# Routing weights and scan rows by DMA, a multiplication on GpSimd, and the first stages of a layer by halves

## The chip, the cores and the metric

The kernel is one program on one NeuronCore of a Trainium2 chip, written engine by engine with explicit semaphores. TensorE (PE) multiplies matrices, VectorE (DVE), ScalarE (ACT) and GpSimd (POOL) work on tiles of 128 partitions, and SyncE (SP) issues nearly all DMAs. Each engine runs its own instruction list strictly in order. The metric is the device time of one launch in microseconds; lower is better.

## The reference

Two layers run over 2048 tokens of width 128, in float32:

```python
xn = layernorm(x)
x = x + attention(xn) + moe64(xn)     # 16 heads, local window of 64 and global keys; 64 experts of width 64, the best 6, and a shared one
xn = layernorm(x)
x = x + mamba(xn) + moe16(xn)         # two Mamba blocks; 16 experts of 128x128, the best 6

# moe64, every expert computed for every token, weighted by comb (0 where not chosen):
h = silu(xn @ eg[e].T) * (xn @ eu[e].T);  routed += comb[:, e] * (h @ ed[e].T)

# one Mamba block, 256 channels, 16 states per channel:
x_in, z = split(x @ in_w.T);  xc = silu(causal_conv4(x_in) + b)
dt, B, C = split(xc @ xp_w.T)                    # 64, 16, 16
dt = softplus(dt @ dtp_w.T + dtp_b)
h_t = exp(dt_t * A) * h_(t-1) + dt_t * B_t * xc_t;  y_t = sum over states of h_t * C_t
y = (y + xc * D) * silu(z);  x = rmsnorm(mlp(y @ out_w.T) + residual)
```

## The kernel before, in words

The tokens go in four chunks of 512. A chunk passes through attention and the 64-expert block ("tokens" work of layer 0), then through two Mamba blocks (blocks l = 0 and 1, "states" work) with the 16-expert block beside them. The states of chunk c run beside the attention and the experts of chunk c+1: `merged(c)` sorts two lists of steps by accumulated cost from the table `COST` and every engine's program runs its part of the steps in that order. So the list of each engine interleaves steps of both kinds, and a step that waits holds up what stands behind it on that engine. Chunk 0 has its attention and experts with no states beside them; the last chunk has its states with little beside them.

**Experts.** The 64 experts are 32 pairs, each one step (n = 1 to 32; n = 0 is the shared expert). On PE a step is three 128x128x512 float32 products, each shown as two passes (gate L645, up L647, and L630, the down projection of the step before, which sums into one PSUM bank) and a bfloat16 product L654, which spreads the two routing weights of each token over 64 partitions each. ACT takes tanh of the gate (L894). DVE has three multiplications of 128x512: (tanh+1)*gate (L1243), times up (L1252), times the spread weight (L1254); the last gives `hid` (stored in tile `prob`), which the next down projection reads. Expert weights come through a ring of 4.

**Scan.** A step of the scan is one of the 16 states, for 256 channels as two halves of 128. ACT computes the decays exp(dt*A): half 0 into PSUM bank `pm[:,0]` (L970), half 1 into the SBUF tile `dA` (L967). POOL computes the addend dBu = du*B for both halves in one 128x1024 instruction (L1560), with the row B of that state, which a DMA spreads over all partitions (`b_row`, ring of 4). DVE runs the recurrence, one TENSOR_TENSOR_SCAN for each half (L1409, L1412), copies out the last state (L1418), and multiplies the result of the state before by its row C (L1421), which PE has spread into PSUM (L760). PE sums the products over the states (L735). An addend for state i waits until the scans of state i-2 have left its buffer.

**Start of a Mamba block.** In order: input projection on PE (L708), copies to `xi` (ACT L810), convolution of four taps (DVE L1346, L1351), SiLU (ACT L929), projections to dt, B and C (PE L715, L718), a copy of the 64 rows of dt (ACT), the second dt projection (PE L726), softplus by Abs, Exp, Ln on ACT (L946 to L951) and five DVE operations (L1382 to L1392), du = dt*xc and the first addends on POOL (L1549, L1560), the first scan. Five DVE operations (L1359 to L1366) split B and C into bfloat16 parts for the spread; the B rows go to DRAM and come back.

## Time and profile before

| | us |
|---|---|
| median of 3 runs | 1703.91 (1699.72 to 1712.42) |
| the profiled execution's own time | 1696.91 |
| its span | 1695.1 |
| PE busy | 1256.8 (74%) |
| DVE busy | 1233.1 (73%) |
| ACT busy | 570.3 (34%) |
| POOL busy | 406.4 (24%) |
| mean granted TensorE clock | 0.799 of full speed |

The busy shares are averages over stages with different limits, so the stages are read one by one: a stretch of the timeline shows which instruction follows which without a gap, and the distance between two instructions of the same line is the period of that stage. The profiled execution stands 7.0 us below the median of the timed runs.

### The profile page before, as it was taken

To read this page: it belongs to the slowest core of one execution; us is meant where nothing else is said; L and a number is where in the kernel's file an instruction comes from. 1 tells how busy PE (TensorE), PEld (TensorE's weight loads), DVE (VectorE), ACT (ScalarE), POOL (GpSimd) and SP (SyncE) were. 2 spreads that over 40 slices of the span, in tenths; PEclk is the share of its full clock that TensorE was granted. 3 is DMA by queue.
4 is the path that set the end of the run, shared out by engine and by line. 5 is a ranking of instruction groups with operands and counts; after the bars stand their busy time and mean duration, and the time that the engine had idled before them with its cause. 6 is when DMAs were issued, how large, how long until landed. Compare 5 with 4: busy or idle time off the path is not lost.

```text
span 1695.1 us, 17217 instructions
## 1 busy us (share of the span) xinstructions
PE 1256.8 (74%) x5737; PEld 695.5 (41%) x5737; DVE 1233.1 (73%) x2016; ACT 570.3 (34%) x1253; POOL 406.4 (24%) x208
## 2 busy tenths in 40 slices
...
DMA packets 49273, 71.43 MB, mean 42 GB/s; under 512 B 7745, under 2 KB 29793, under 8 KB 49057
## 3 DMA queue, kind: packets, MB, share of 16 engines
...
## 4 chain that ended last, share of the span: by engine, by line
PE 45%; DVE 30%; issue 13%; ACT 5%; POOL 3%; DVEq 0%; POOLq 0%; ACTq 0%
DVE hs L1412 7%; DVE hs L1409 5%; PE pa L645 4%; PE pa L630 4%; PE pa L647 4%; PE pa L476 4%; PE pa L546 4%; PE pa L680 3%; PE pm L735 2%; PE pa L574 2%; DVE rot L1243 2%; POOL dBu L1560 2%; DVE yT L1351 2%; DVE rot L1252 2%; PE pm L708 2%
## 5 line engine op out<-in xcount | busy, mean ns | idle before, releaser
L1560 POOL TENSOR_TENSOR dBu<-du,b_row 128x1024 f32<-128x1024 f32 x128 | 318.4, 2487 | 196.2 <-DVE hs L1412 192.4
L970 ACT ACTIVATE pm<-dt,w_a_neg 128x512 f32<-128x512 f32 x128 | 88.4, 690 | 351.7 <-DVE hs L1409 351.4
L760 PE MATMUL pm<-bc_p,w_sel_bc 96*128 96x512 bf16 x128 | 59.4, 464 | 179.8 <-DVE hs L1421 176.0
L1412 DVE TENSOR_TENSOR_SCAN hs<-dA,state,dBu 128x512 f32<-128x512 f32 x128 | 179.3, 1401 | 0.0
L1409 DVE TENSOR_TENSOR_SCAN hs<-pm,state,dBu 128x512 f32<-128x512 f32 x128 | 163.3, 1276 | 21.8 <-POOL dBu L1560 21.8
L735 PE MATMUL pm<-w_ident,hs 128*128 128x128 f32 x1024 | 164.0, 314 | 0.0
L1421 DVE TENSOR_TENSOR hs<-hs,pm 128x1024 f32<-128x1024 f32 x128 | 156.3, 1221 | 5.8 <-PE pm L760 1.4
L735 PEld LDWEIGHTS pm<-w_ident,hs 128*128 128x128 f32 x1024 | 148.2, 165 | 25.9 <-issue 18.3
L894 ACT ACTIVATE rot<-pa 128x512 f32<-128x512 f32 x132 | 78.1, 592 | 218.5 <-PE pa L645 211.2
L1243 DVE SCALAR_TENSOR_TENSOR rot<-rot,pa 128x512 f32<-128x512 f32 x132 | 90.2, 683 | 69.5 <-ACT rot L894 69.3
L630 PE MATMUL pa<-prob,ring 128*128 128x512 f32 x256 | 131.1, 594 | 4.6 <-DVE prob L1254 4.6
L645 PE MATMUL pa<-xn1T,ring 128*128 128x512 f32 x256 | 131.1, 594 | 0.0
L647 PE MATMUL pa<-xn1T,ring 128*128 128x512 f32 x256 | 130.7, 592 | 0.0
L866 ACT ACTIVATE prob<-pa,neg_max 128x128 f32<-128x128 f32 x256 | 90.3, 367 | 102.8 <-DVE neg_max L1111 102.3
L1128 DVE COPY probT<-pa 128x512 f32<-128x512 f32 x80 | 55.0, 688 | 92.0 <-PE pa L476 91.8
L1531 POOL TENSOR_TENSOR mr<-ms,root 128x4 f32<-128x4 f32 x12 | 12.1, 1010 | 453.3 <-DVE ms L1446 453.3
L967 ACT ACTIVATE dA<-dt,w_a_neg 128x512 f32<-128x512 f32 x128 | 92.2, 720 | 82.7 <-DVE hs L1412 43.3
L760 PEld LDWEIGHTS pm<-bc_p,w_sel_bc 96*128 96x128 bf16 x128 | 13.1, 102 | 256.4 <-DVE hs L1421 243.2
L680 PE MATMUL pa<-probT,w_expert_w 128*128 128x512 f32 x128 | 80.9, 721 | 25.6 <-DVE probT L1338 25.6
L1252 DVE TENSOR_TENSOR rot<-rot,pa 128x512 f32<-128x512 f32 x128 | 87.9, 687 | 4.6 <-DVE rot L1243 0.2
L1254 DVE TENSOR_TENSOR prob<-rot,pa 128x512 f32<-128x512 f32 x128 | 87.9, 686 | 4.5
L546 PE MATMUL pa<-kT,qT 32*64 32x128 f32 x1024 | 88.9, 325 | 0.0
...
## 6 DMA issues: line engine op xcount, KB each, us to landing
b_row<-b_rows SPq DMA_DIRECT2D x128, 256.0 KB, 3.2
ring<-in_experts SPq DMA_DIRECT2D x128, 192.0 KB, 2.3
...
xin<-in_x SPq DMA_DIRECT2D x4, 256.0 KB, 2.9
...
out_y<-fin ACTq DMA_DIRECT2D x4, 256.0 KB, 2.2
...
```

Source lines behind the costliest of these rows:

```text
L546: last = pe.matmul(bank[half * WINDOW:(half + 1) * WINDOW, g * P:(g + 1) * P], qT[rows, g, q0:q0 + WINDOW], kT[rows, g, q0:q0 + P], start= ...
L630: pe.matmul(pa[:, 3, 0:N(c)], w, hid[:, n % 2, 0:N(c)], start=False, stop=(n == M - 1)).then_inc(moe_d.sem, 1)
L645: pe.matmul(pa[:, 0, 0:N(c)], expert(pair, 0), xT, start=True, stop=True).then_inc(moe_g.sem, 1)
L647: pe.matmul(pa[:, 1, 0:N(c)], expert(pair, 1), xT, start=True, stop=True)
L680: pe.matmul(pa[:, 3, 0:N(c)], expert_w[:, e, :], xw[:, e % 2, 0:N(c)], start=(e == 0), stop=(e == E1 - 1))\
L735: last = pe.matmul(pm[:, 2 + j, k * P:(k + 1) * P], hs[:, i % 3, j, k * P:(k + 1) * P], ident[:, :], is_transpose=True, start=(s == 0 and ...
L1243: dve.scalar_tensor_tensor(up[:, n % 2, 0:N(c)], gate_act[:, n % 2, 0:N(c)], 1.0, pa[:, 0, 0:N(c)], ALU.add, ALU.mult)\
L1252: dve.tensor_tensor(up[:, n % 2, 0:N(c)], up[:, n % 2, 0:N(c)], pa[:, 1, 0:N(c)], ALU.mult).then_inc(moe_up.sem, 1)
L1409: dve.tensor_tensor_scan(hs[:, i % 3, 0, 0:N(c)], pm[:, 0, 0:N(c)], dBu[:, i % 2, 0, 0:N(c)], state[:, l, 0, s:s + 1], ALU.mult, ALU.add). ...
L1412: dve.tensor_tensor_scan(hs[:, i % 3, 1, 0:N(c)], dA[:, i % 2, 1, 0:N(c)], dBu[:, i % 2, 1, 0:N(c)], state[:, l, 1, s:s + 1], ALU.mult, AL ...
L1421: dve.tensor_tensor(hs[:, i % 3, :, 0:N(c)], hs[:, i % 3, :, 0:N(c)], pm[:, 1, 0:N(c)].unsqueeze(1).to_broadcast([P, HALVES, N(c)]), ALU.m ...
L1560: alone(dbu_ok, c, i + 1, pool.tensor_tensor(dBu[:, i % 2, :, 0:N(c)], du[:, :, 0:N(c)], b_row[:, i % B_RING, 0:N(c)].unsqueeze(1).to_broa ...
```

## The change: routing weights, rows C, and halves

The routing weights are no longer split into three bfloat16 parts and spread by PE. They are transposed in float32 during the attention's turn 14, stored to DRAM, and for each pair two DMAs on SP's queue spread one row over 64 partitions each (`comb_row`, ring of 3). GpSimd multiplies the hidden values by them (L1554 of the changed kernel) in place of DVE. The gate projections alternate between PSUM banks 0 and 2, the down projection lags by two steps instead of one, and the ring of expert weights has 6 places.

The C rows are spread by DMA as the B rows are (`c_row`, ring of 4), so the product on PE goes, the multiplication by C (L1434) reads two SBUF tiles, and the PSUM bank that it leaves takes the decay of the second half. An addend also waits for the multiplication by C of three states before.

At the start of a Mamba block the input projection, copies, convolution, SiLU, softplus, du and the first addends go half by half; the two dt projections are folded into one 256x256 weight, computed once at the start of the program; the bfloat16 split of B and C goes; three of the softplus operations on DVE stand ahead of the Ln's end.

The core of the diff (the indentation that all lines share is left out):

```diff
-PER, RING = 1, 4
-B_RING = 4
+PER, RING = 1, 6
+COMB_RING = 3
+COMB_TURN = 14
+B_RING, C_RING = 4, 4
...
+def comb_load(c, pair):
+    if pair >= COMB_RING:
+        sp.wait_ge(moe_h.sem, moe_h.at(c, pair - COMB_RING + 1))
+    for e in range(2):
+        sp.dma_start(comb_row[e * INTER:(e + 1) * INTER, pair % COMB_RING, 0:N(c)],
+                     t["comb_rows"][c, 2 * pair + e, 0:N(c)].partition_broadcast(INTER)).then_inc(comb_in[pair % COMB_RING].sem, 16)
...
-        experts(c, n - 1 + RING)
+    if n >= 2 and n - 2 + COMB_RING < PAIRS:
+        comb_load(c, n - 2 + COMB_RING)
+    if n >= 3 and n - 3 + RING < LOADS:
+        experts(c, n - 3 + RING)
...
+def c_load(c, i):
+    l, s = divmod(i, DS)
+    if s < C_RING:
+        sp.wait_ge(dt_ok.sem, dt_ok.at(c, 2 * (l + 1)))
+    else:
+        sp.wait_ge(hc_ok.sem, hc_ok.at(c, i - C_RING + 1))
+    sp.dma_start(c_row[:, i % C_RING, 0:N(c)], t["bc_rows"][c * LAYERS + l, DS + s, 0:N(c)].partition_broadcast(P))\
+        .then_inc(c_in[i % C_RING].sem, 16)
...
-    pe.wait_ge(moe_s.sem, moe_s.at(c, n))
...
-    pe.matmul(pa[:, 0, 0:N(c)], expert(pair, 0), xT, start=True, stop=True).then_inc(moe_g.sem, 1)
+    pe.wait_ge(moe_s.sem, moe_s.at(c, n - 1))
+    pe.matmul(pa[:, gate_bank(n), 0:N(c)], expert(pair, 0), xT, start=True, stop=True).then_inc(moe_g.sem, 1)
     pe.wait_ge(moe_up.sem, moe_up.at(c, n))
-    pe.matmul(pa[:, 1, 0:N(c)], expert(pair, 1), xT, start=True, stop=True)
-    if n == 1:
-        pe.wait_ge(rt_ok.sem, rt_ok.at(c, 1))
-    else:
-        pe.wait_ge(moe_h.sem, moe_h.at(c, n - 1))
-
-    h, i = divmod(pair, PAIRS // 2)
-    pe.matmul(pa[:, 2, 0:N(c)], sel_moe[:, i * P:(i + 1) * P], combT[:, h, 0:N(c)], start=True, stop=True).then_inc(moe_u.sem, 1)
-    moe_down(c, n - 1)
+    pe.matmul(pa[:, 1, 0:N(c)], expert(pair, 1), xT, start=True, stop=True).then_inc(moe_u.sem, 1)
+    if n >= 2:
+        moe_down(c, n - 2)
     if n == M - 1:
+        moe_down(c, n - 1)
         moe_down(c, n)
...
-    last.then_inc(dt_ps.sem, 1)
+        pe.wait_ge(cv_ok.sem, cv_ok.at(c, 2 * l + j + 1))
+        for m in range(HALVES):
+            last = pe.matmul(pm[:, m, 0:N(c)], dt_w[:, l, j, m * P:(m + 1) * P], xc[:, j, 0:N(c)],
+                             start=(j == 0), stop=(j == 1))
+            if j:
+                last.then_inc(dt_ps.sem, 1)
+        last = pe.matmul(pm[0:2 * DS, 2, 0:N(c)], xp_bc[:, l, j, :], xc[:, j, 0:N(c)],
+                         start=(j == 0), stop=(j == 1))
+    last.then_inc(bc_ps.sem, 1)
...
-    if s:
-        pe.wait_ge(hc_ok.sem, hc_ok.at(c, i - 1))
-        spread(c, 1, DS + s - 1, c_ps)
+    if s == 2:
+        pe.wait_ge(bc_src_ok.sem, bc_src_ok.at(c, l + 1))
     if s >= 2:
...
+    act.wait_ge(in_x.sem, in_x.at(c, 3 * l + 1))
+    for j in range(HALVES):
+        act.wait_ge(in_ps.sem, in_ps.at(c, 3 * l + 1 + j))
+        copy(xi[:, l, j, TAPS - 1:TAPS - 1 + N(c)], pm[:, j, 0:N(c)]).then_inc(in_x.sem, 1)
+    act.wait_ge(in_ps.sem, in_ps.at(c, 3 * l + 3))
+    act.wait_ge(y_v.sem, y_v.at(c, Y_GATE * l))
+    act.activation(sz[:, :, 0:N(c)], pm[:, 2:4, 0:N(c)], ACT.Silu).then_inc(in_z.sem, 1)
...
+def m_soft(c, l):
     act.wait_ge(sp_a.sem, sp_a.at(c, 2 * l + 1))
     act.activation(sp_l[:, :, 0:N(c)], sp_e[:, :, 0:N(c)], ACT.Ln, bias=1.0).then_inc(sp_a.sem, 1)
...
+def decay1(c, i):
+    l, s = divmod(i, DS)
+    if s == 0:
+        act.wait_ge(dt_ok.sem, dt_ok.at(c, 2 * l + 2))
+    act.wait_ge(scan_ok.sem, scan_ok.at(c, i))
+    act.activation(pm[:, 1, 0:N(c)], dt[:, 1, 0:N(c)], ACT.Exp, scale=A_neg[:, l, 1, s:s + 1])\
+        .then_inc(dA1_ok.sem, 1)
...
-    dve.scalar_tensor_tensor(up[:, n % 2, 0:N(c)], gate_act[:, n % 2, 0:N(c)], 1.0, pa[:, 0, 0:N(c)], ALU.add, ALU.mult)\
+    if n >= 3:
+        dve.wait_ge(moe_h.sem, moe_h.at(c, n - 2))
+    dve.scalar_tensor_tensor(up[:, n % 2, 0:N(c)], gate_act[:, n % 2, 0:N(c)], 1.0, pa[:, gate_bank(n), 0:N(c)], ALU.add, ALU.mult)\
         .then_inc(moe_s.sem, 1)
     dve.wait_ge(moe_s.sem, moe_s.at(c, n + 1))
     dve.wait_ge(moe_u.sem, moe_u.at(c, n + 1))
-    dve.wait_ge(moe_d.sem, moe_d.at(c, max(n - 1, 0)))
     if n == 0:
         dve.scalar_tensor_tensor(hid[:, 0, 0:N(c)], up[:, 0, 0:N(c)], 0.5, pa[:, 1, 0:N(c)], ALU.mult, ALU.mult)\
             .then_inc(moe_up.sem, 1)
         return
     dve.tensor_tensor(up[:, n % 2, 0:N(c)], up[:, n % 2, 0:N(c)], pa[:, 1, 0:N(c)], ALU.mult).then_inc(moe_up.sem, 1)
-    dve.wait_ge(moe_up.sem, moe_up.at(c, n + 1))
-    dve.tensor_tensor(hid[:, n % 2, 0:N(c)], up[:, n % 2, 0:N(c)], pa[:, 2, 0:N(c)], ALU.mult).then_inc(moe_h.sem, 1)
...
+    dve.wait_ge(cv_ok.sem, cv_ok.at(c, 2 * l))
+    done = 8 * l
+    last_of = [0, 0]
+    for k, j in ((0, 0), (1, 0), (0, 1), (2, 0), (1, 1), (3, 0), (2, 1), (3, 1)):
+        done += 1
+        if k == 0:
+            dve.wait_ge(in_x.sem, in_x.at(c, 3 * l + 2 + j))
+            dve.tensor_scalar(cv[:, j, 0:N(c)], xi[:, l, j, 0:N(c)], conv_w[:, l, j, 0:1], conv_b[:, l, j:j + 1],
+                              ALU.mult, ALU.add).then_inc(cv_v.sem, 1)
+        else:
+            dve.wait_ge(cv_v.sem, cv_v.at(c, last_of[j]))
+            dve.scalar_tensor_tensor(cv[:, j, 0:N(c)], xi[:, l, j, k:k + N(c)], conv_w[:, l, j, k:k + 1],
+                                     cv[:, j, 0:N(c)], ALU.mult, ALU.add).then_inc(cv_v.sem, 1)
+        last_of[j] = done
...
-    dve.wait_ge(sp_pos.sem, sp_pos.at(c, l + 1))
-    dve.tensor_tensor(dt[:, :, 0:N(c)], dt[:, :, 0:N(c)], sp_l[:, :, 0:N(c)], ALU.add).then_inc(sp_v.sem, 1)
+    for j in range(HALVES):
+        dve.scalar_tensor_tensor(sp_l[:, j, 0:N(c)], sp_d[:, j, 0:N(c)], 0.0, sp_l[:, j, 0:N(c)], ALU.is_gt, ALU.mult)\
+            .then_inc(sp_v.sem, 1)
+        dve.wait_ge(sp_v.sem, sp_v.at(c, n + 4 + j))
+        dve.tensor_tensor(dt[:, j, 0:N(c)], dt[:, j, 0:N(c)], sp_l[:, j, 0:N(c)], ALU.add).then_inc(dt_ok.sem, 1)
...
 def recur(c, l, s, i):
-    dve.wait_ge(dbu_ok.sem, dbu_ok.at(c, i + 1))
+    dve.wait_ge(dbu_ok.sem, dbu_ok.at(c, 2 * i + 1))
...
     dve.wait_ge(dA1_ok.sem, dA1_ok.at(c, i + 1))
-    dve.tensor_tensor_scan(hs[:, i % 3, 1, 0:N(c)], dA[:, i % 2, 1, 0:N(c)], dBu[:, i % 2, 1, 0:N(c)],
+    dve.tensor_tensor_scan(hs[:, i % 3, 1, 0:N(c)], pm[:, 1, 0:N(c)], dBu[:, i % 2, 1, 0:N(c)],
                            state[:, l, 1, s:s + 1], ALU.mult, ALU.add).then_inc(scan_ok.sem, 1)
...
-    dve.wait_ge(c_ps.sem, c_ps.at(c, i + 1))
+    arrived = c_in[i % C_RING]
+    dve.wait_ge(arrived.sem, arrived.at(c, 16 * (i // C_RING + 1)))
     dve.tensor_tensor(hs[:, i % 3, :, 0:N(c)], hs[:, i % 3, :, 0:N(c)],
-                      pm[:, 1, 0:N(c)].unsqueeze(1).to_broadcast([P, HALVES, N(c)]), ALU.mult).then_inc(hc_ok.sem, 1)
+                      c_row[:, i % C_RING, 0:N(c)].unsqueeze(1).to_broadcast([P, HALVES, N(c)]), ALU.mult).then_inc(hc_ok.sem, 1)
...
+def moe(c, n):
+    if n == 0:
+        return
+    settle()
+    arrived = comb_in[(n - 1) % COMB_RING]
+    pool.wait_ge(arrived.sem, arrived.at(c, 32 * ((n - 1) // COMB_RING + 1)))
+    pool.wait_ge(moe_up.sem, moe_up.at(c, n + 1))
+    pool.wait_ge(moe_d.sem, moe_d.at(c, n - 1))
+    alone(moe_h, c, n, pool.tensor_tensor(
+        hid[:, n % 2, 0:N(c)], up[:, n % 2, 0:N(c)], comb_row[:, (n - 1) % COMB_RING, 0:N(c)], ALU.mult))
...
+def first_addend(c, l):
+    i = l * DS
+    arrived = b_in[i % B_RING]
+    for j in range(HALVES):
+        settle()
+        pool.wait_ge(dt_ok.sem, dt_ok.at(c, 2 * l + j + 1))
+        pool.wait_ge(cv_ok.sem, cv_ok.at(c, 2 * (l + 1)))
+        alone(du_ok, c, 2 * l + j + 1, pool.tensor_tensor(
+            du[:, j, 0:N(c)], dt[:, j, 0:N(c)], xc[:, j, 0:N(c)], ALU.mult))
+        settle()
+        pool.wait_ge(arrived.sem, arrived.at(c, 16 * (i // B_RING + 1)))
+        alone(dbu_ok, c, 2 * i + j + 1, pool.tensor_tensor(
+            dBu[:, i % 2, j, 0:N(c)], du[:, j, 0:N(c)], b_row[:, i % B_RING, 0:N(c)], ALU.mult))
...
     pool.wait_ge(arrived.sem, arrived.at(c, 16 * (i // B_RING + 1)))
     pool.wait_ge(scan_ok.sem, scan_ok.at(c, max(i - 1, 0)))
-    alone(dbu_ok, c, i + 1, pool.tensor_tensor(
+    pool.wait_ge(hc_ok.sem, hc_ok.at(c, max(i - 2, 0)))
+    pool.tensor_tensor(
         dBu[:, i % 2, :, 0:N(c)], du[:, :, 0:N(c)], b_row[:, i % B_RING, 0:N(c)].unsqueeze(1).to_broadcast([P, HALVES, N(c)]),
-        ALU.mult))
+        ALU.mult).then_inc(dbu_ok.sem, 2)
+    last_of[:] = [(dbu_ok, dbu_ok.at(c, 2 * i + 2))]
```

The next two lists are VectorE, then GpSimd, in the stage where scan and expert steps alternate (chunk 1, block 1). Names: `hs` is the scan's output, `dBu` the addend, `state` the kept state, `rot` holds gate and up values, `prob` the hidden values, `pa` and `pm` are PSUM, `wide_tmp` holds the C rows. VectorE before:

```order
L1409 SCALAR_TENSOR_TENSOR hs<-pm,state,dBu 128x512
L1412 SCALAR_TENSOR_TENSOR hs<-dA,state,dBu 128x512
L1418 TENSOR_REDUCE state<-hs 128x2
L1421 TENSOR_TENSOR hs<-hs,pm 128x1024
L1243 SCALAR_TENSOR_TENSOR rot<-rot,pa 128x512
L1252 TENSOR_TENSOR rot<-rot,pa 128x512
L1254 TENSOR_TENSOR prob<-rot,pa 128x512
```

VectorE now, in the same place:

```order
L1420 SCALAR_TENSOR_TENSOR hs<-pm,state,dBu 128x512
L1424 SCALAR_TENSOR_TENSOR hs<-pm,state,dBu 128x512
L1430 TENSOR_REDUCE state<-hs 128x2
L1434 TENSOR_TENSOR hs<-hs,wide_tmp 128x1024
L1267 SCALAR_TENSOR_TENSOR rot<-rot,pa 128x512
L1275 TENSOR_TENSOR rot<-rot,pa 128x512
```

One multiplication has left each round; the multiplication by C now has both inputs in SBUF, and the second scan one of its two wide inputs in PSUM. GpSimd around the same stage, before:

```order
L1531 TENSOR_TENSOR mr<-ms,root 128x4
L1549 TENSOR_TENSOR du<-dt,xc 128x1024
L1560 TENSOR_TENSOR dBu<-du,b_row 128x1024 x16
L1531 TENSOR_TENSOR mr<-ms,root 128x4 x2
L1526 TENSOR_TENSOR rs<-ve,root 128x4 x2
```

GpSimd now, from the start of the same block:

```order
L1544 TENSOR_TENSOR mr<-ms,root 128x4
L1581 TENSOR_TENSOR du<-dt,xc 128x512
L1585 TENSOR_TENSOR dBu<-du,b_row 128x512
L1581 TENSOR_TENSOR du<-dt,xc 128x512
L1585 TENSOR_TENSOR dBu<-du,b_row 128x512
L1594 TENSOR_TENSOR dBu<-du,b_row 128x1024 x4
L1554 TENSOR_TENSOR prob<-rot,comb_row 128x512
L1594 TENSOR_TENSOR dBu<-du,b_row 128x1024
L1554 TENSOR_TENSOR prob<-rot,comb_row 128x512
L1594 TENSOR_TENSOR dBu<-du,b_row 128x1024
```

A `hid` multiplication now stands ahead of each addend; it waits for the second VectorE multiplication of its expert step.

VectorE at the start of block 1 of the last chunk, before (`yT` is the convolution, `bc_p` and `m` the bfloat16 parts, `dA` and `dBu` hold softplus values):

```order
L1346 TENSOR_SCALAR yT<-xi,w_conv_w,w_conv_b 128x512 x2
L1351 SCALAR_TENSOR_TENSOR yT<-xi,w_conv_w,yT 128x512 x6
L1359 CAST bc_p<-pm 96x512
L1361 TENSOR_TENSOR m<-pm,bc_p 96x512
L1363 CAST bc_p<-m 32x512
L1364 CAST bc_p<-m 32x512
L1366 TENSOR_TENSOR bc_p<-m,bc_p 32x512
L1376 TENSOR_SCALAR dt<-pm,w_dtp_b 128x512 x2
L1382 TENSOR_SCALAR dA<-dA 128x1024
L1384 TENSOR_TENSOR dA<-dA 128x1024
L1386 SCALAR_TENSOR_TENSOR dBu<-dA,dBu 128x1024
L1389 TENSOR_TENSOR dBu<-dBu,dA 128x1024
```

The same place now:

```order
L1370 TENSOR_SCALAR yT<-xi,w_conv_w,w_conv_b 128x512
L1374 SCALAR_TENSOR_TENSOR yT<-xi,w_conv_w,yT 128x512 x5
L1386 TENSOR_SCALAR dt<-pm,w_dtp_b 128x512 x2
L1389 TENSOR_SCALAR wide_tmp<-wide_tmp 128x1024
L1391 TENSOR_TENSOR du<-wide_tmp 128x1024
L1394 TENSOR_TENSOR dt<-dt,du 128x1024
L1400 SCALAR_TENSOR_TENSOR dBu<-wide_tmp,dBu 128x512
L1403 TENSOR_TENSOR dt<-dt,dBu 128x512
L1400 SCALAR_TENSOR_TENSOR dBu<-wide_tmp,dBu 128x512
L1403 TENSOR_TENSOR dt<-dt,dBu 128x512
```

The split of B and C (L1359 to L1366) is gone, and what follows the Ln is four operations on halves (L1400, L1403) where it was five on both halves.

## Rows read from the trace of the kernel before

**Rows 1.** The page: share of the chain that ended last, by engine.
```profile
PE 45%; DVE 30%; issue 13%; ACT 5%; POOL 3%; DVEq 0%; POOLq 0%; ACTq 0%
```

**Rows 2.** Windows: start:end, length, busy us (instructions) of PE, PEld, DVE, ACT, POOL, clock, DMA share, GB/s.
```profile
500.00:550.00 50.00, 35.89 (x143) 18.76 (x144) 49.10 (x62) 15.34 (x25) 18.59 (x8) 1.00 0.25 73
550.00:600.00 50.00, 47.64 (x140) 22.29 (x139) 35.60 (x53) 14.06 (x28) 0.77 (x1) 1.00 0.20 55
...
665.00:690.00 25.00, 10.46 (x37) 5.73 (x38) 23.88 (x25) 6.17 (x9) 16.40 (x8) 0.64 0.14 42
```

**Rows 3.** Timeline, scan beside experts: start, us, engine, line, operation, out<-in, shapes, count.
```profile
511.10 2.37 POOL L1560 TENSOR_TENSOR dBu<-du,b_row 128x1024 f32<-128x1024 f32 x1 [3.35 <-DVE hs L1412]
...
514.19 1.27 DVE L1409 TENSOR_TENSOR_SCAN hs<-pm,state,dBu 128x512 f32<-128x512 f32 x1
515.38 1.26 DVE L1412 TENSOR_TENSOR_SCAN hs<-dA,state,dBu 128x512 f32<-128x512 f32 x1
...
516.72 1.22 DVE L1421 TENSOR_TENSOR hs<-hs,pm 128x1024 f32<-128x1024 f32 x1
517.86 0.68 DVE L1243 SCALAR_TENSOR_TENSOR rot<-rot,pa 128x512 f32<-128x512 f32 x1
518.57 0.69 DVE L1252 TENSOR_TENSOR rot<-rot,pa 128x512 f32<-128x512 f32 x1
...
519.90 1.28 DVE L1409 TENSOR_TENSOR_SCAN hs<-pm,state,dBu 128x512 f32<-128x512 f32 x1
```

**Rows 4.** Timeline: an addend on GpSimd and a scan with two SBUF inputs.
```profile
679.28 2.34 POOL L1560 TENSOR_TENSOR dBu<-du,b_row 128x1024 f32<-128x1024 f32 x1
679.44 3.27 DVE L1412 TENSOR_TENSOR_SCAN hs<-dA,state,dBu 128x512 f32<-128x512 f32 x1
```

**Rows 5.** Timeline: the multiplication by C, one input in PSUM, over an addend.
```profile
1604.73 1.22 DVE L1421 TENSOR_TENSOR hs<-hs,pm 128x1024 f32<-128x1024 f32 x1
1604.82 2.36 POOL L1560 TENSOR_TENSOR dBu<-du,b_row 128x1024 f32<-128x1024 f32 x1 [1.25 <-DVE hs L1412]
```

**Rows 6.** Timeline, scan beside the query and key projections.
```profile
695.51 1.27 POOL L1521 TENSOR_TENSOR kT<-rot 128x512 f32<-128x512 f32 x1 [0.55 <-DVE rot L1092]
696.86 3.16 POOL L1560 TENSOR_TENSOR dBu<-du,b_row 128x1024 f32<-128x1024 f32 x1
699.08 0.74 DVE L1090 SCALAR_TENSOR_TENSOR rot<-pa,w_aug_k,tab 128x512 f32<-128x512 f32 x1
700.56 1.27 POOL L1521 TENSOR_TENSOR kT<-rot 128x512 f32<-128x512 f32 x1 [0.55 <-DVE rot L1092]
```

**Rows 7.** Timeline of PE, experts with no scan beside them.
```profile
559.85 1.02 PE L645 MATMUL pa<-xn1T,ring 128*128 128x512 f32 x2
...
561.57 0.38 PE L654 MATMUL pa<-combT,w_sel_moe 128*128 128x512 bf16 x1
561.78 1.02 PE L630 MATMUL pa<-prob,ring 128*128 128x512 f32 x2
```

**Rows 8.** Timeline, start of block 1, last chunk.
```profile
1562.01 6.29 PE L708 MATMUL pm<-xlT,w_in_w 128*128 128x512 f32 x8 [0.69 <-ACT xlT L810]
1565.89 1.02 ACT L810 ACTIVATE xi<-pm 128x1024 f32<-128x1024 f32 x1 [3.83 <-PE pm L708]
...
1573.07 3.67 PE L715 MATMUL pm<-xc,w_xp_dt 128*64 128x512 f32 x4 [4.77 <-ACT xc L929]
...
1578.95 1.98 PE L726 MATMUL pm<-dtr,w_dtp_w 64*128 64x512 f32 x4
...
1585.91 1.06 ACT L951 ACTIVATE dBu<-dA 128x1024 f32<-128x1024 f32 x1
...
1597.59 1.28 DVE L1409 TENSOR_TENSOR_SCAN hs<-pm,state,dBu 128x512 f32<-128x512 f32 x1 [4.98 <-POOL dBu L1560]
```

**Rows 9.** The page's DMA issues: queue, count, KB each, us from issue to landing.
```profile
b_row<-b_rows SPq DMA_DIRECT2D x128, 256.0 KB, 3.2
ring<-in_experts SPq DMA_DIRECT2D x128, 192.0 KB, 2.3
```

More of the change, by code:

```diff
@@ L269, in build @@
         x_in, tab_in, y_out = signal("x_in", 16), signal("tab_in", 16), signal("y_out", 16)
-        w_in = [signal(f"w_in{r}", 16 * LOADS // RING) for r in range(RING)]
+        w_in = [signal(f"w_in{r}", 16 * len(range(r, LOADS, RING))) for r in range(RING)]
         ln_v, ln_rs = signal("ln_v", 4, 6), signal("ln_rs", 2)
```

283 lines of the change are left out of this document (120 added, 163 removed).

## The prediction

> **What bounds the kernel now.** I read the page's chain first: PE ends 45% of it and DVE 30% [rows 1], so no single engine bounds the program and it has to be read by stages. The windows then show which engine fills which stage. Where scan and expert steps alternate, DVE is busy 49.10 of 50 us and PE 35.89; where experts run alone, PE is busy 47.64 of 50 and DVE 35.60 [rows 2]. The timeline gives the periods.
>
> Scan beside experts: one round on DVE is two scans, the multiplication by C and three multiplications for an expert, from 514.19 to 519.90, 5.71 us with no gap [rows 3]. Some 11 such rounds stand in each of chunks 1 to 3, 33 in all. GpSimd's addend takes 2.37 there and is done long before it is needed.
>
> Scan beside the query and key projections: the distance of two `kT` rows, 5.05 us [rows 6]; some 7 rounds in each of three chunks, 21.
>
> Experts alone: gate and up take 1.72 together (559.85 to 561.57), the spread product 0.21, the down projection another 0.86: 2.79 us a step, PE never idle [rows 7]. There are some 31 such steps in chunk 0 and 19 in each later chunk, 88.
>
> Start of a block: 35.58 us from the input projection to the first scan (1562.01 to 1597.59), a chain through PE, ACT, DVE and POOL in which nearly each waits for the one before [rows 8]. It occurs eight times; twice nothing else runs beside it.
>
> **The part that speaks against the change** is in two small groups. An addend on GpSimd that started at 679.28 ran until 681.62; a scan with both wide inputs in SBUF, issued at 679.44, took 3.27 and ended at 682.71, 1.09 after the addend [rows 4]. Alone it takes 1.26 [rows 3]. So the DVE instruction waited for the GpSimd one. The multiplication by C, with one input in PSUM, ran over an addend at its usual 1.22 [rows 5]. After the change the two exchange roles: the second scan reads its decay from PSUM, the multiplication by C reads two SBUF tiles. The Trainium skill says the same as a rule (page "SBUF — State Buffer", section "Who interferes with whom"): a DVE instruction with two SBUF inputs contends with a GpSimd instruction that reads SBUF, and whichever issues second blocks fully. By it the multiplication by C pays in each round in which an addend runs when it comes due; rows 4 agree, for a scan, with 3.27 against 1.26.
>
> **The sum, part by part.**
>
> *Scan beside experts.* GpSimd now does `hid` ahead of each addend. A 128x512 product there lasts 1.27 and the next instruction follows 1.35 after its start [rows 6]. From the end of the expert step's last DVE multiplication: hand-over to GpSimd 0.14 (1.48 from 699.08 to 700.56, less two DVE operations of some 0.67) [rows 6], `hid` 1.35, addend 2.37 [rows 3]: it ends at 3.86. DVE has meanwhile done two scans and the copy of the state, 2.53 (514.19 to 516.72), and asks for C at 2.53. It waits until 3.86, ends 1.09 later [rows 4], and the two expert multiplications follow with 0.72 and 0.69 less an overlap of 0.08: 6.28 us against 5.71, though one multiplication has gone. That is +0.57 x 33 = **+18.8**. Were C not held up, the round would lose the third multiplication, some 0.71 as 517.86 to 518.57, and take 5.00: -23.4. These are the ends; I take the first, because the order puts every addend behind a `hid` and rows 4 show the wait.
>
> *Scan beside the projections.* The same loop with `kT` in place of `hid`: 1.48 for two DVE operations and the hand-over, 1.35 + 2.37 + 1.09 - 0.08: 6.21 against 5.05, +1.16 x 21 = **+24.4**. The addend there now lasts 3.16 [rows 6], since it is itself held up by the scan; that costs DVE nothing, and the other end, with no wait of C, is DVE's own 2.53 + 1.14 (516.72 to 517.86) + 1.34 = 5.01: -0.04 x 21 = -1.
>
> *Experts alone.* The spread product goes: -0.21 x 88 = **-18.5**. Cover: DVE has two multiplications instead of three in 2.58 us, and GpSimd's 1.35 is hidden by the lag of two steps, since a down projection now comes 5.2 us after its up projection. Without that cover GpSimd's hand-over would stand in the step and the gain is nothing: the other end is 0. The routing rows are 256 KB a pair; a B row of that size lands in 3.2 us, the expert weights (192 KB) in 2.3 [rows 9], and 7.74 - 1.27 = 6.5 us lie between the freeing of a place (ring of 3) and its next use. Hidden.
>
> *C rows.* 128 more loads of 256 KB. Beside experts the DMAs are now 25% busy at 73 GB/s [rows 2]; with 512 KB more in a round of 6.28 us it is some 150 GB/s, about half of their time. I cost them nothing; each has four places of the ring, over 14 us, against 3.2 [rows 9]. The spread product for C on PE lay behind DVE: nothing.
>
> *Start of a block.* The chain from the first dt projection to the end of the second is 7.86 (1573.07 to 1580.93); with the folded weight only the second half's two products remain, at 0.99 to 1.84 each by the same rows: -4.2 to -5.9. From the end of Ln (1586.97) to the first scan are 10.62; now two DVE operations on halves (0.68 and 0.69), du and an addend by halves (1.27 each) and three hand-overs: 4.3, so -6.3. The copy waits for one product of 1.57 (6.29 over 4) instead of two: -1.5. Against that stand a copy of B and C ahead of the Ln, +0.6, and the B row, which now leaves only as the Ln begins (1.06 long) and goes through two DMAs: at 3.2 each [rows 9] and with half an addend of 1.27 behind it the first scan comes 6.6 after the Ln's end, not 4.3: +2.3. Together about -10 [rows 8]; ends -13 (B row in time) and -3 (two DMAs of twice that length). I take -8 where nothing else runs (twice), -7 beside projections and routing (three times), -6 inside the attention (three times), where PE is shared: -16 - 21 - 18 = **-55**.
>
> *The rest.* Folding the dt weight at the start of the program +3, the shorter way of the routing weights into the experts -3, scan alone +2 (addend and C meet there by a hair: 0.14 + 2.37 against 2.53). The split of B and C on DVE is inside the starts. **+2**.
>
> Sum: 18.8 + 24.4 - 18.5 - 55 + 2 = **-28** on the profiled 1696.9, 1669. The timed runs' median stands 7.0 above that execution, so I give 1672; the forecast's own range is 1645 to 1690 (starts at -13 or -3 instead of -10, experts alone at half).
>
> **Rivals.**
>
> A. GpSimd and C do not meet (the addend's turn comes earlier, or the wait is shared out differently). Then the first two terms are -23.4 and -1, the sum -96, the time some 1604. For it: the addend now waits for an earlier C, as if to stay clear of it. Against it: that wait is long met when `hid` releases GpSimd. Chance 0.16.
>
> B. TensorE's clock falls in the scan stages. Where PE was busy 10.46 of 25 us the granted clock was 0.64, where 35.89 of 50 it was 1.00 [rows 2]. PE loses about 0.64 of its 4.1 us a round (the spread products of C and of the weights) and the round grows to 6.28: 55% busy, in between. At half clock its 3.45 become 6.9, longer than DVE's round: +1.19 x 33 = +39 for +19. Time 1692. Chance 0.15.
>
> C. The change does only part of what it says: the starts give half, since PE or B rows end the chain there, or experts alone gain nothing as GpSimd stands in their way. Time 1690 to 1700. Chance 0.12.
>
> D. Slower: routing rows come late. The place of a pair is freed by its `hid`, and SP's queue, in order, carries expert, B and C loads between. It decides where issue, wait and landing exceed 6.5 us. At 9 us a step takes (9 + 1.27) / 3 = 3.42 instead of 2.58, +0.84 x 88 = +74 on the forecast: 1746. Landing times of 2.3 to 3.2 [rows 9] speak against it. Chance 0.12.
>
> **Numbers.** Forecast 0.45. About 1% is what a measurement of this kernel can tell from no change: below 1687 or above 1721. Faster: the forecast but for a sliver, A, and a fifth of B and C: 0.65. Slower: D and a little of C: 0.13. The rest, 0.22, is within. The range goes from A with its bounds, 1597, to the top of C, 1712, which leaves out D and the tails. The forecast, B and C stand close: 1645 to 1700 holds them.
>
> **What would show it.** In the changed profile: the multiplication by C (L1434) at some 2.4 us beside experts and 1.22 in scan alone; the addend there starting as `hid` ends; a round of 6.2 to 6.3 and, beside projections, 6.2; experts alone at 2.58 with PE unbroken; 27 to 28 us from input projection to first scan. Wrong if C is at 1.22 throughout, if the clock in these rounds is not 1.00, if a step of experts alone waits for `comb_row`, or if the first addend waits for `b_row` longer than 2 us.

## The result, and the profile after

The changed kernel takes 1696.24 us (median of 19 runs, 1680.04 to 1707.06), the kernel before 1707.39 in the same runs: ratio 0.9938, interval 0.9917 to 0.9959. That is 11 us faster, where 32 were forecast. The time lies above the forecast's own range, which ended at 1690, and inside the wide range to 1712 that takes in the rivals: the size of the gain was missed. Ratios, here and below, leave out executions over 1.5% above the fastest of their kernel. The profiled execution of the kernel before (1696.91) lies 10 us below its median of these 19 runs, that of the changed one (1694.83) 1 us below its own, so below not spans but stretches of the profiles are compared. One stretch is left out of that: chunk 0's first expert step comes at 122 to 137 us in the profiles of kernels that do almost the same until there: by and large the later, the lower the granted clock (0.77 up to 122 us in the kernel before, 0.67 in the latest, `swap_early`).

The page of the changed kernel: engines, the costliest groups that matter, and the rows' DMAs.

```profile
PE 1235.9 (73%) x5473; PEld 697.0 (41%) x5473; DVE 1185.2 (70%) x1847; ACT 575.3 (34%) x1269; POOL 568.5 (34%) x352
...
L1594 POOL TENSOR_TENSOR dBu<-du,b_row 128x1024 f32<-128x1024 f32 x120 | 281.9, 2349 | 96.6 <-DVE hs L1434 86.6
...
L1554 POOL TENSOR_TENSOR prob<-rot,comb_row 128x512 f32<-128x512 f32 x128 | 166.6, 1301 | 340.5 <-DVE rot L1275 329.3
L1434 DVE TENSOR_TENSOR hs<-hs,wide_tmp 128x1024 f32<-128x1024 f32 x128 | 232.3, 1815 | 4.4
...
comb_row<-comb_rows SPq DMA_DIRECT2D x256, 128.0 KB, 3.0
b_row<-bc_rows SPq DMA_DIRECT2D x128, 256.0 KB, 3.6
wide_tmp<-bc_rows SPq DMA_DIRECT2D x128, 256.0 KB, 3.4
```

The multiplication by C takes 1815 ns on average for the same 1024 columns as ever: 57 of its 128 instances take 2.0 to 2.9 us, the others 1.22 or 1.23. The rows land in 3.0 to 3.6 us; no C and no `hid` waits for one.

Timeline of DVE and GpSimd, scan beside experts [rows 3 before]:

```profile
497.25 1.27 POOL L1554 TENSOR_TENSOR prob<-rot,comb_row 128x512 f32<-128x512 f32 x1 [2.63 <-DVE rot L1275]
...
498.65 2.34 POOL L1594 TENSOR_TENSOR dBu<-du,b_row 128x1024 f32<-128x1024 f32 x1
...
499.47 2.60 DVE L1434 TENSOR_TENSOR hs<-hs,wide_tmp 128x1024 f32<-128x1024 f32 x1
502.00 0.68 DVE L1267 SCALAR_TENSOR_TENSOR rot<-rot,pa 128x512 f32<-128x512 f32 x1
502.71 0.69 DVE L1275 TENSOR_TENSOR rot<-rot,pa 128x512 f32<-128x512 f32 x1
...
505.85 2.62 DVE L1434 TENSOR_TENSOR hs<-hs,wide_tmp 128x1024 f32<-128x1024 f32 x1
```

`hid` (L1554) starts once the second expert multiplication has ended, the addend follows until 500.99, and C, issued at 499.47, ends at 502.07: 1.08 after the addend. The round is 6.38 (499.47 to 505.85) against 5.71. The window of [rows 2], with its columns:

```profile
500.00:550.00 50.00, 33.74 (x112) 17.66 (x112) 49.48 (x47) 14.61 (x24) 27.89 (x17) 0.90 0.51 148
```

The granted clock is 0.90 there, where it was 1.00; VectorE is busy for 49.48 of the 50 us.

Beside the projections, two successive multiplications by C:

```profile
1101.65 2.52 DVE L1434 TENSOR_TENSOR hs<-hs,wide_tmp 128x1024 f32<-128x1024 f32 x1
...
1107.87 2.52 DVE L1434 TENSOR_TENSOR hs<-hs,wide_tmp 128x1024 f32<-128x1024 f32 x1
```

6.22 instead of 5.05. Experts alone on PE, from one gate to the next [rows 7 before]:

```profile
206.18 1.02 PE L682 MATMUL pa<-xn1T,ring 128*128 128x512 f32 x2
207.03 1.02 PE L684 MATMUL pa<-xn1T,ring 128*128 128x512 f32 x2
207.89 1.02 PE L667 MATMUL pa<-prob,ring 128*128 128x512 f32 x2
208.75 1.02 PE L682 MATMUL pa<-xn1T,ring 128*128 128x512 f32 x2
```

2.57 instead of 2.79, PE unbroken. Start of block 1 in the last chunk [rows 8 before]:

```profile
1572.27 5.11 PE L740 MATMUL pm<-xlT,w_in_w 128*128 128x512 f32 x8 [0.69 <-ACT xlT L836]
...
1589.45 1.06 ACT L979 ACTIVATE dBu<-wide_tmp 128x1024 f32<-128x1024 f32 x1
...
1594.05 1.59 POOL L1585 TENSOR_TENSOR dBu<-du,b_row 128x512 f32<-128x512 f32 x1
1595.67 1.28 DVE L1420 TENSOR_TENSOR_SCAN hs<-pm,state,dBu 128x512 f32<-128x512 f32 x1 [1.16 <-POOL dBu L1585]
```

23.4 instead of 35.6; the first addend did not wait for its B row.

The stretches of the two profiles, in us (first instructions of the steps; chunks 1, 2, 3 where three stand):

| stretch | before | after | forecast of the difference, in all | measured, in all |
|---|---|---|---|---|
| experts of chunk 0 | 90.2 | 82.8 | -6.5 | -7.4 |
| last expert to last key projection (start of block 0, scans beside projections) | 90.9, 93.5, 93.3 | 99.9, 99.4, 99.7 | +3.4 | +21.3 |
| from there to the next experts (attention, start of block 1) | 166.3, 162.6, 162.9 | 162.4, 166.0, 165.3 | -18 to -20 | +1.9 |
| experts of chunks 1 to 3 | 143.2, 143.2, 143.3 | 143.3, 144.6, 145.0 | +6.8 | +3.2 |
| last expert of chunk 3 to the last scan | 241.8 | 216.8 | -14 (two starts, +2 for scan alone) | -25.0 |

Two stretches fall short: the second by 18, the third by 20 to 22. The last gives 11 more than forecast.

### The profile page after: what moved, and what is told of

The parts are those of the page before. It is cut to its first block and busy times, and to the rows that moved or that the text cites. A ratio compares the mean times of both kernels' runs of the same rounds, so it can differ in the third digit from the quotient of the medians.

```text
span 1692.8 us, 17598 instructions
## 1 busy us (share of the span) xinstructions
PE 1235.9 (73%) x5473; PEld 697.0 (41%) x5473; DVE 1185.2 (70%) x1847; ACT 575.3 (34%) x1269; POOL 568.5 (34%) x352
## 5 line engine op out<-in xcount | busy, mean ns | idle before, releaser
L773 PE MATMUL pm<-w_ident,hs 128*128 128x128 f32 x1024 | 184.1, 339 | 224.7 <-DVE hs L1434 224.7
L1594 POOL TENSOR_TENSOR dBu<-du,b_row 128x1024 f32<-128x1024 f32 x120 | 281.9, 2349 | 96.6 <-DVE hs L1434 86.6
L1554 POOL TENSOR_TENSOR prob<-rot,comb_row 128x512 f32<-128x512 f32 x128 | 166.6, 1301 | 340.5 <-DVE rot L1275 329.3
L1434 DVE TENSOR_TENSOR hs<-hs,wide_tmp 128x1024 f32<-128x1024 f32 x128 | 232.3, 1815 | 4.4
L997 ACT ACTIVATE pm<-dt,w_a_neg 128x512 f32<-128x512 f32 x128 | 88.5, 692 | 369.7 <-DVE hs L1420 369.6
L1267 DVE SCALAR_TENSOR_TENSOR rot<-rot,pa 128x512 f32<-128x512 f32 x132 | 90.2, 684 | 115.4 <-ACT rot L921 115.4
L1424 DVE TENSOR_TENSOR_SCAN hs<-pm,state,dBu 128x512 f32<-128x512 f32 x128 | 161.0, 1258 | 6.9 <-POOL dBu L1585 6.5
L1420 DVE TENSOR_TENSOR_SCAN hs<-pm,state,dBu 128x512 f32<-128x512 f32 x128 | 163.2, 1275 | 3.3 <-POOL dBu L1585 2.1
L682 PE MATMUL pa<-xn1T,ring 128*128 128x512 f32 x256 | 143.7, 646 | 0.0
L684 PE MATMUL pa<-xn1T,ring 128*128 128x512 f32 x256 | 137.4, 619 | 1.9 <-DVE rot L1275 1.9
L1005 ACT ACTIVATE pm<-dt,w_a_neg 128x512 f32<-128x512 f32 x128 | 88.5, 692 | 67.3 <-DVE hs L1424 65.2
L582 PE MATMUL pa<-kT,qT 32*64 32x128 f32 x1024 | 96.4, 344 | 0.0
L1581 POOL TENSOR_TENSOR du<-dt,xc 128x512 f32<-128x512 f32 x16 | 22.9, 1428 | 218.4 <-DVE dt L1403 205.0
L582 PEld LDWEIGHTS pa<-kT,qT 32*64 32x64 f32 x1024 | 76.1, 173 | 27.7 <-issue 27.7
```

What stands on the lines that cost most here:

```text
L582: last = pe.matmul(bank[half * WINDOW:(half + 1) * WINDOW, g * P:(g + 1) * P], qT[rows, g, q0:q0 + WINDOW], kT[rows, g, q0:q0 + P], start= ...
L682: pe.matmul(pa[:, gate_bank(n), 0:N(c)], expert(pair, 0), xT, start=True, stop=True).then_inc(moe_g.sem, 1)
L684: pe.matmul(pa[:, 1, 0:N(c)], expert(pair, 1), xT, start=True, stop=True).then_inc(moe_u.sem, 1)
L773: last = pe.matmul(pm[:, 2 + j, k * P:(k + 1) * P], hs[:, i % 3, j, k * P:(k + 1) * P], ident[:, :], is_transpose=True, start=(s == 0 and ...
L1005: act.activation(pm[:, 1, 0:N(c)], dt[:, 1, 0:N(c)], ACT.Exp, scale=A_neg[:, l, 1, s:s + 1])\
L1267: dve.scalar_tensor_tensor(up[:, n % 2, 0:N(c)], gate_act[:, n % 2, 0:N(c)], 1.0, pa[:, gate_bank(n), 0:N(c)], ALU.add, ALU.mult)\
```

## The experiments

All kernels are edits of the changed kernel; times are medians, ratios are to the kernel before in the same runs.

**Is C held up by the addend?** Where a scan step follows an expert step on GpSimd, the addend goes ahead of `hid` (`listed` holds GpSimd's steps in order):

```diff
+for m in range(len(listed) - 1):
+    name, c, k = listed[m]
+    if name in ('moe',) and (name != "qk" or k) and listed[m + 1][0] == "scan" and 0 < listed[m + 1][2] % (DS + 1) < DS - 1:
+        listed[m:m + 2] = [listed[m + 1], listed[m]]
```

> Only GpSimd's order changes: where a scan step follows an expert step, the addend of the scan step stands ahead of the hid multiplication. Theory (the multiplication by C, with two SBUF inputs, is held up by the addend that hid has delayed): the addend then runs under the two expert multiplications and the first scan, C takes 1.22 instead of 2.6, the round falls from 6.38 to about 5.0, 33 rounds give -40 to -45 against the changed kernel (some 1652). Rival (C is slow because its row comes from a DMA, or because two SBUF inputs and a broadcast are slow under the DMAs' traffic): C stays at 2.6 and the time stays at some 1696.

1658.56, ratio 0.9727 (0.9696 to 0.9758): 38 us faster than the changed kernel. The experts of chunks 1 to 3 take 130 us instead of 143 to 145.

With `('moe', 'qk')`, so that the copies of the projections, but for the first of a chunk, go behind the addend too:

> As the run before, and GpSimd's copies of the query and key projections also stand behind the addend. Theory of the hold-up: a round beside projections falls from about 6.2 to about 5.0, 21 rounds give a further -20 to -25 (some 1630). Rival (the rounds beside projections are longer because of something else, such as PE at a lower clock): nothing beyond the run before.

1617.75, ratio 0.9506 (0.9465 to 0.9547), another 41 us. The timeline of this kernel, DVE and GpSimd, scan beside experts:

```profile
500.15 2.36 POOL L1594 TENSOR_TENSOR dBu<-du,b_row 128x1024 f32<-128x1024 f32 x1 [1.34 <-DVE hs L1434]
...
502.59 1.27 POOL L1554 TENSOR_TENSOR prob<-rot,comb_row 128x512 f32<-128x512 f32 x1
...
503.81 1.23 DVE L1434 TENSOR_TENSOR hs<-hs,wide_tmp 128x1024 f32<-128x1024 f32 x1
...
508.86 1.23 DVE L1434 TENSOR_TENSOR hs<-hs,wide_tmp 128x1024 f32<-128x1024 f32 x1
```

The addend starts with the end of C and is done, with `hid` behind it, when the next C is due at 503.81: C is back at 1.23 and the round at 5.05. The rival, slow rows, falls: the same rows arrive by the same DMAs. The profile does not carry the whole 41 us: the execution that was profiled (1633.94) is the slowest of the six, and lies 25 below that of the run before (1658.71). Of these 25, the stretch up to the last projection accounts for 22 (101.1 becomes 92.5 in chunk 3).

**The turn of the routing weights in the attention.** First without it:

```diff
-elif n == COMB_TURN:
-    rt_turn(c)
-    pe.wait_ge(rt_ok.sem, rt_ok.at(c, 1))
...
-copy(combT[:, 0:N(c)], pa[0:E0, 2, 0:N(c)]).then_inc(rt_ok.sem, 1)
+copy(combT[:, 0:N(c)], xn1T[0:E0, WINDOW:WINDOW + N(c)]).then_inc(rt_ok.sem, 1)
```

> Leaves out the transposes of the routing weights inside the attention (the rows are copied from another tile instead, so the experts are weighted by wrong numbers), and with them PE's wait for their copy. Theory (the wait of 1 to 2.3 us at turn 14, and the lower clock that PE has from there on, are what made the attention 2 to 5 us longer in each chunk): -12 to -25 against the changed kernel. Rival (the attention is longer because the stages of the Mamba block fall differently into it): -3 to +3.

1690.32, ratio 0.9905 (0.9872 to 0.9937), 6 us faster: between the two expectations, and not clear of the changed kernel's interval. In the changed kernel the turn looks so on PE, chunk 3:

```profile
1242.52 0.66 PE L512 MATMUL pa<-w_ident,prob 128*128 128x128 f32 x4
...
1245.01 0.63 PE L655 MATMUL pa<-w_ident,comb 128*64 128x128 f32 x4
1247.89 1.12 PE L512 MATMUL pa<-w_ident,prob 128*128 128x128 f32 x4 [2.25 <-ACT combT L836]
```

PE waits 2.25 for ScalarE's copy, which stands behind exponentials; the same four transposes (L512) take 0.66 ahead of the wait and 1.12 behind it.

Then with the transposes ahead of the scores of the next step on PE, and the copy ahead of the exponentials:

```diff
+if n == COMB_TURN + 1:
+    rt_turn(c)
 if n + 1 < S:
     scores(c, n + 1)
...
```

> The transposes stand ahead of the next scores on PE, and ScalarE copies them ahead of its exponentials, so that PE's wait lies under the scores. Theory of the wait at turn 14: PE waits less than 0.5 instead of 1 to 2.3 us, -4 to -15. Rival (the wait does not end the chain): -2 to +2.

1691.84, ratio 0.9926 (0.9891 to 0.9962): 4 us better, not clear of the changed kernel's interval. With the two swaps:

> The two swaps and the early transposes of the routing weights. Theory (the wait at turn 14 costs what leaving it out gave, some 6 us): -3 to -8 against the two swaps alone (1617.75). Rival (in the swapped order another chain ends the attention): -2 to +2.

1612.10, ratio 0.9452 (0.9425 to 0.9480), 5.7 us better than the swaps alone, with intervals that overlap from 0.9465 to 0.9480. Three runs point the same way, 4 to 6 us, and none is clear of noise by itself; the forecast had -3 for the new way of the weights.

**Is it the order of the steps?** The change deletes the step `m_xp`, and the sorted lists put 9 scans instead of 8 ahead of the last key projection. The step comes back, with its cost of 3 and without work on any engine:

```diff
-start_m = "m_in m_xz m_conv m_silu m_dt m_exp m_bc m_soft"
+start_m = "m_in m_xz m_conv m_silu m_xp m_dt m_exp m_bc m_soft"
```

> The changed kernel with the step m_xp back in the list of the start's steps, with its weight of 3 and no work on any engine, so that only the sorted order moves: 8 scans instead of 9 stand ahead of the last key projection in each of chunks 0 to 2. Theory (the deleted step moved a scan ahead of the projections, and the token work, which ends the chain, pays a round of about 6.2 for it three times): -12 to -20 against the changed kernel, from the last expert step to the last projection about 93 instead of 99.5 us. Rival (the earlier scan is saved later, or the gain of the starts went elsewhere): -3 to +3.

1700.42, ratio 0.9965 (0.9946 to 0.9984): 4 us slower, the theory of this run falls. The stretch to the last projection is 95.8, 99.2 and 100.0 with 8 scans; the start of block 0 is 1.8 to 3.3 us longer, as its first scan now stands behind more of the router's operations on VectorE, and in the last chunk 6.6.

> The run with both swaps on GpSimd, and the step's weight back as in the run before. Theory: a round beside projections is about 5.0 there, so -10 to -15 against the 1617.75 of the two swaps. Rival: no difference.

1637.67, ratio 0.9596 (0.9569 to 0.9623): 20 us slower than the swaps alone. By its profile the stretch from the last expert to the last scan is 8 longer than in theirs; the rest is not traced. With the empty step behind the start (`m_soft m_pad`), which leaves the start early:

> The changed kernel with a step of weight 3 and no work behind the start's last step, so that in the sorted order the start stays early (and its DVE steps together), while 8 scans instead of 9 stand ahead of the last key projection in chunks 0 to 2. Theory (the scan moved ahead of the projections is what took back the shorter start): from the last expert step to the last projection 93 to 95 us instead of 99.5, -12 to -18 against the changed kernel. Rival (DVE's wait for the rest of the start is only moved): -4 to +4.

1695.47, ratio 0.9932 (0.9910 to 0.9954): no difference in time. The stretch did shrink, to 93.1, 96.0 and 97.0, by 13 us in all, but that behind it grew by 5 (166.6, 166.5, 165.8), and in this profile chunk 0's first expert step came at 136.4 us, 9 later than in the changed kernel's. With the swaps, weights 3 and 6:

> The two swaps on GpSimd with that step of weight 3 behind the start. Theory: -8 to -15 against the two swaps alone (1617.75), some 1605. Rival: 1614 to 1622.

1622.66, ratio 0.9501 (0.9475 to 0.9527): no gain.

> As the run before with weight 6: one scan and one projection alternate more evenly, and an expert step stands ahead of the second scan. Theory: as the run before, within 5 us. Rival: 1614 to 1622.

1619.53, ratio 0.9468 (0.9437 to 0.9500): not told apart from the swaps alone. So the extra scan is in the 18 us that the second stretch missed, by the trace, yet taking it out was not worth its length in the whole.

**What is a start worth?** Three extra products on GpSimd ahead of the first addend, in block 1 of chunks 0 to 2 (the second kernel has `l == 0`):

```diff
+if l == 1 and c < CHUNKS - 1:
...
+    for _ in range(3):
+        pool.tensor_tensor(dBu[:, (i + 1) % 2, :, 0:N(c)], xc[:, :, 0:N(c)], xc[:, :, 0:N(c)], ALU.mult).then_inc(extra.sem, 1)
...
```

> The changed kernel with three extra 128x1024 products on GpSimd (about 7 us, of which 1.4 replace the wait for the B row) ahead of the first addend of block 1 in chunks 0 to 2, whose results nobody reads: the start in the attention is as long again as before the change. Theory (the start in the attention does not end the chain, so that its 5 to 6 us shorter way gave nothing): -3 to +4 against the changed kernel. Rival (it does, and its gain was lost elsewhere): +14 to +18.

1717.27, ratio 1.0062 (1.0038 to 1.0087), 21 us slower, for starts that are 4.9 to 6.0 us longer in the profile: making this start longer costs its full length, so my theory that it does not end the chain falls too.

> The same three products ahead of the first addend of block 0 in chunks 0 to 2, beside router and projections. Theory (DVE waits there in order, so that this start ends the chain): +12 to +20 against the changed kernel. Rival (the tokens' router and projections end it): -3 to +4.

The 12 runs have their median at 1716.30, 20 us slower; the ratio 0.9949 (0.9913 to 0.9985) rests on the four fastest alone. Their clocks are 0.789 to 0.802 against 0.775 to 0.784. In the profile, which is not of these four, the stretch to the last projection grew by 3.6, 6.1 and 7.3. The time is not settled. That the stretch grows is read from this one profile, at a clock of 0.78.

**Why did the shorter start in the attention give nothing?** In the changed kernel's lists the first scan and the last softplus operations stand ahead of the attention's last step. PE at its end in chunk 3, before:

```profile
1255.22 1.92 PE L579 MATMUL pa<-vg,probT 128*128 128x32 f32 x8 [2.04 <-DVE probT L1128]
1264.25 1.11 PE L476 MATMUL pa<-w_ident,o_tok 128*128 128x128 f32 x4 [7.11 <-DVE o_tok L1148]
```

and in the changed kernel:

```profile
1282.22 1.92 PE L618 MATMUL pa<-vg,probT 128*128 128x32 f32 x8 [5.63 <-DVE probT L1162]
1287.46 1.11 PE L512 MATMUL pa<-w_ident,o_tok 128*128 128x128 f32 x4 [3.33 <-DVE o_tok L1182]
```

9.15 and 8.96: the start is 6 us shorter, PE's wait is the same. On DVE alone, the first scan moves behind the attention's last step (`listed` holds DVE's steps; the second kernel has `('scan', 'm_soft')` and moves the last softplus operations too):

```diff
+for c in range(1, CHUNKS):
+    end = max(m for m, step in enumerate(listed) if step[:2] == ("att", c))
+    moved = [step for step in listed[:end] if step in (("m_soft", c - 1, 1), ("scan", c - 1, DS + 1)) and step[0] in ('scan',)]
+    rest = [step for step in listed[:end + 1] if step not in moved]
+    listed[:end + 1] = rest + moved
```

> The changed kernel with only VectorE's order moved at three places: in chunks 1 to 3 the first scan of block 1 stands behind the last attention step (its division and the last o_tok) instead of ahead of it, as it stood before the change. Theory (the shorter start in the attention gave nothing because the first scan, with its wait for the first addend, was sorted ahead of the attention's last step, so that PE waits for it): PE's wait for the last o_tok falls from 3.3 to about 1 us, the expert block starts some 4 us earlier in each of three chunks, -8 to -14. Rival (the attention ends with PE's work at its clock, and DVE's order changes nothing): -3 to +3.

1700.24, ratio 0.9971 (0.9949 to 0.9994), 4 us slower.

> As the run before, and the four softplus operations on halves that follow the Ln also stand behind the attention's last step. Theory: PE's waits at the end of the attention (5.6 for the last probT and 3.3 for the last o_tok) shrink to about 2 together, -15 to -22 against the changed kernel, less what the later scans take back. Rival: -3 to +3.

1704.89, ratio 0.9995 (0.9972 to 1.0019): 9 us slower. The waits went as expected; the last row of PE here, chunk 3:

```profile
1295.16 1.12 PE L512 MATMUL pa<-w_ident,o_tok 128*128 128x128 f32 x4 [0.96 <-DVE o_tok L1182]
```

But the attention did not become shorter. Windows from the last scan of block 0 to the first expert step of chunk 3 (columns as in [rows 2]): before, changed, and with both moves, each from its own kernel.

```profile
1144.28:1268.51 124.23, 105.02 (x781) 70.23 (x780) 71.81 (x154) 55.55 (x172) 7.62 (x4) 0.73 0.03 11
```

```profile
1161.24:1290.44 129.20, 110.84 (x787) 73.55 (x786) 72.55 (x153) 59.89 (x178) 11.44 (x7) 0.71 0.08 27
```

```profile
1176.49:1308.13 131.64, 111.54 (x788) 73.68 (x786) 72.50 (x153) 59.77 (x178) 11.40 (x7) 0.71 0.08 26
```

PE is busy for 105.0, 110.8 and 111.5 us with six or seven instructions more, at a granted clock of 0.73, 0.71 and 0.71; what it is not busy is 19.2, 18.4 and 20.1. So the wait that the moves took from PE is back elsewhere in the window, and ScalarE shows where. The end of Ln (L951, then L979), the first scan, ScalarE's last decay and the experts' first tanh, which ends the window; before, changed, and with both moves:

```profile
1254.87 1.06 ACT L951 ACTIVATE dBu<-dA 128x1024 f32<-128x1024 f32 x1
...
1266.57 1.28 DVE L1409 TENSOR_TENSOR_SCAN hs<-pm,state,dBu 128x512 f32<-128x512 f32 x1 [2.37 <-POOL dBu L1560]
...
1267.88 0.69 ACT L970 ACTIVATE pm<-dt,w_a_neg 128x512 f32<-128x512 f32 x1 [4.34 <-DVE hs L1409]
1268.51 0.58 ACT L894 ACTIVATE rot<-pa 128x512 f32<-128x512 f32 x1
```

```profile
1276.19 1.06 ACT L979 ACTIVATE dBu<-wide_tmp 128x1024 f32<-128x1024 f32 x1
...
1282.13 1.28 DVE L1420 TENSOR_TENSOR_SCAN hs<-pm,state,dBu 128x512 f32<-128x512 f32 x1
...
1289.81 0.69 ACT L1005 ACTIVATE pm<-dt,w_a_neg 128x512 f32<-128x512 f32 x1 [0.48 <-DVE hs L1424]
1290.44 0.58 ACT L921 ACTIVATE rot<-pa 128x512 f32<-128x512 f32 x1
```

```profile
1291.95 1.06 ACT L979 ACTIVATE dBu<-wide_tmp 128x1024 f32<-128x1024 f32 x1
...
1296.07 1.92 PE L673 MATMUL pa<-xn1T,w_sg_w 128*128 128x512 f32 x2
...
1307.50 0.69 ACT L1005 ACTIVATE pm<-dt,w_a_neg 128x512 f32<-128x512 f32 x1 [0.48 <-DVE hs L1424]
1308.13 0.58 ACT L921 ACTIVATE rot<-pa 128x512 f32<-128x512 f32 x1
```

Each time the tanh follows a decay on ScalarE without a gap, and this decay waited for a scan: the experts begin when ScalarE's list reaches them. From the end of Ln to the first scan are 10.64 us before and 4.88 now, but to the tanh 12.58 and 13.20. The reason is the list: six decays stand between Ln and tanh where four stood, and they wait for two scan steps where they waited for half of one. So the shorter start was taken back on ScalarE.

In the changed kernel PE ends the product that the tanh reads 0.16 us ahead of it. Two paths from the start thus meet there, one through DVE's order and `o_tok`, one through ScalarE's decays, and the moves shorten the first alone. With both moves that product (L673) is done 10 us before the tanh, which comes 15.12 after Ln. So these moves could not show what the wait for the last `o_tok` costs by itself.

Two more profiles bear this out. With the three extra products in the attention the first scan comes 10.8 after Ln, as before the change, and the tanh 19.1 after it. In `swap_pad6` four decays stand there again, and the tanh comes 10.8 after Ln. Chunks 2 and 3 agree within 0.1 in each of these kernels; in chunk 1 the changed kernel's 14.15 has a wait of 1.4 for the B row in it. No run moved the tanh by itself, so this is read from traces. Ahead of Ln the window is 4.4 us longer than before in chunk 3 (4.6 and 0.5 in chunks 2 and 1): the turn's wait of 2.25 is in it, and the lower clock; how they share it is open.

The two combinations:

> The two swaps on GpSimd, the early transposes, and the move of the run before. Theory: -10 to -20 against the 1612.1 without the move, some 1597. Rival: 1608 to 1616.

1616.57, ratio 0.9488 (0.9456 to 0.9521): 4 us slower than without the move, not clear of it.

> The two swaps, the early transposes, the first scan behind the attention's last step, and the step of weight 6 behind the start. Theory (what the single runs gave adds up: -8 to -14 for the scan, -0 to -5 for the weight): some 1600. Rival: 1608 to 1616.

1606.15, ratio 0.9415 (0.9370 to 0.9460): the fastest of all, 101 us below the kernel before and 90 below the changed one. Of its parts only the swaps are clear of noise by themselves, and its interval overlaps that of the swaps with the early turn.

## Why the prediction missed, step by step

- **C held up by the addend: held.** 6.28 and 6.21 were forecast for the two rounds, 6.38 and 6.22 measured, C ends 1.08 after the addend (1.09 forecast), and 33 rounds beside experts were held as forecast. That two GpSimd instructions in the other order give 78 us back, 2.5 times the gain forecast for the whole change, was in the prediction only as the time of rival A (1604): the swapped kernel reached 1618. Rival A itself failed: its "addend's turn comes earlier" is what the swap had to make.
- **Experts alone: held** (-0.22 a step, -7.4 in chunk 0 for -6.5). Rival D had no part: no `hid` waited for a row.
- **DMA rows: held.** 3.4 to 3.6 for the 256 KB rows instead of 3.2, hidden.
- **Starts, their lengths: held, in the last chunk mis-sized.** -7.4 to -7.9 beside projections for -7, -5.1 to -6.2 in the attention for -6; -11.2 and -12.2 in the last chunk for -8, since the B row was in time, one of the ends given.
- **"-6 inside the attention (three times)": failed.** The starts are that much shorter up to the first scan, and the stretch is 1.9 longer in all instead of 18 shorter. The step ended the path at the first scan. What the next stage waits for is the experts' first tanh, which stands on ScalarE behind decays, and the changed list has those of one more scan step ahead of it: from Ln to the tanh 13.20 instead of 12.58, though the first scan comes 5.8 sooner. A start made longer goes through to the tanh and costs 21 us.
- **The routing turn, "-3": not borne out.** PE waits 1 to 2.3 us for it in each chunk, a term that the forecast did not have; leaving it out gave 6 us, which is not clear of noise.
- **Beside projections, "21 rounds": failed in the count.** The deleted step moved a ninth scan ahead of the last projection in each chunk: from the first scan to that projection the profile grew by 38 in all, where 24 were forecast. The last expert step hands over 1.5 to 3.2 us later, through GpSimd, 6.5 in all, and the starts gave 2 more than forecast. Together this is what turned +3 into +21 there by the trace; the run that took the scan out shortened the stretch by 13 but not the time, so its price in the whole is not shown.
- **"Scan alone +2": failed, small.** C takes 1.22 or 1.23 throughout the last chunk, and the round there 3.68 as against 3.67.
- **Rival B** (a lower clock in the scan rounds) came in its sign and not in its price. The clock beside experts is 0.90 instead of 1.00, which the prediction itself had named as a sign of being wrong, but VectorE, busy for 49.48 of 50 us, sets the round.
- **Rival C** (1690 to 1700, "only part of what it says") had the time. That it had it is partly luck: the starts in the attention gave nothing, but through ScalarE's list and not by PE's share or late B rows, and experts alone gained in full.
- **A slip in the sum.** The terms give -28 and 1669, and 1669 + 7.0 is 1676; 1672 was put down. So 4 of the 21 us between the forecast gain and the measured one are arithmetic.
- The Trainium skill (page "SBUF — State Buffer", section "Who interferes with whom") has a DVE instruction with two SBUF inputs contend with a GpSimd instruction that reads SBUF, and the one issued second block fully. The trace agrees: C takes 2.60 beside an addend that was issued first and 1.23 without one.
